# Mixer of a state-space layer: norms of two units together, the out projection one tile per unit, the dt tail batch by batch

## The edit

- The norms of two units share one root and one reciprocal. Four small matmuls put the sums of both units, each cut into two pieces of 129 tokens, on four blocks of 32 partitions. The root and the reciprocal then go over 129 columns. The result is written to DRAM, one row per block, and read back to all partitions by two transfers. This is done in the odd units; both normalisations follow in the next even unit.
- The out projection makes one tile in each of the units 3, 4, 5 and 6, in place of two in units 2 and 3. The high and low parts are formed for two units at a time, in units 7, 0, 1 and 2. The buffer of y holds eight units, not four.
- B is kept dense (one SiLU over 128 partitions, not four over 32), and C times B uses 32 rows of the array.
- The dt of the last token is loaded for each batch, not for all batches ahead of the mixer.
- The residual is loaded, added and stored by tiles; the loads and stores of the weight pieces that POOL adds up for the feed-forward layer change their places.

```diff
-    STEP = 5 * GROUPS + 8
+    STEP = 45
+    FIRST = (8, 12, 16, 20, 25, 29, 34, 38)
+    LATER = (0, 4, 9, 13, 19, 24, 30, 35)
+    def sums(b, g):
+        return g % 2 == 1 and not (static(b) and b == 0 and g == 1)
+    def settles(b, g):
+        return g % 2 == 0 and not (static(b) and b == 0 and g < 4)
+    def duo(b, g):
+        return 4 * b + (g - 3) // 2
+    def out_tile(b, g):
+        return g - 3 if 3 <= g <= 6 and not (static(b) and b == 0) else None
+    def splits(b, g):
+        if g == GROUPS - 1:
+            return 8 * b
+        return 8 * (b - 1) + 2 + 2 * g if g < 3 and not (static(b) and b == 0) else None
...
+            def broadcast_rs(b, k):
+                count = 8 * b + (2 * k + 1)
+                sp.wait_ge(normed, count)
+                sp.wait_ge(rs_done, count)
+                sp.dma_start(scratch["rs"], sd[0:P:32, :]).then_inc(rs_out, 16)
+                sp.wait_ge(rs_out, 64 * b + 16 * (k + 1))
+                rows = scratch["rs"].rearrange("(e h) n -> h e n", h=2)
+                sp.dma_start(rs[:, :, 0:L1], rows[0].partition_broadcast(P)).then_inc(rs_in, 16)
+                sp.dma_start(rs[:, :, L1:L], rows[1][:, 1:L1].partition_broadcast(P)).then_inc(rs_in, 16)
...
-                nc.tensor.matmul(pi[q][:, 0:L], ones_g[:, :], sq[:, 0, :], start=True, stop=True).then_inc(tile_full, 1)
+                for e in range(2):
+                    for h in range(2):
+                        rows = slice(32 * (2 * e + h), 32 * (2 * e + h) + 32)
+                        ins = nc.tensor.matmul(pi[q][rows, 0:L1], ones_g[:, :], sq[:, e, P * h:P * h + L1],
+                                               start=True, stop=True)
+                ins.then_inc(tile_full, count)
...
-                        nc.tensor.matmul(pg[:, 0:L], bz[:, g // 4, g % 4, 0:P], cs[:, g // 4, :], start=True, stop=True)
+                        of = slice(SD * (g % 4), SD * (g % 4) + SD)
+                        nc.tensor.matmul(pg[:, 0:L], bs[of, g // 4, 0:P], cs[of, g // 4, :],
+                                         start=True, stop=True, tile_position=(SD * (g % 4), 0))
...
-                        if Mamba.out_half(b, g) is not None:
-                            out_project(tile + Mamba.OUT, q + Mamba.OUT, b - 1, Mamba.out_half(b, g))
+                        if Mamba.out_tile(b, g) is not None:
+                            out_project(tile + Mamba.out(b, g), (q + Mamba.out(b, g)) % PB, b - 1, Mamba.out_tile(b, g))
...
-                for r in range(4):
-                    rows = slice(SD * r, SD * r + SD)
-                    ins = A(bz[rows, :, r, :], acc[rows, 1, :, :], ACT.Silu)
-                ins.then_inc(activated, 1)
+                A(bs[:, :, :], acc[:, 1, :, :], ACT.Silu).then_inc(activated, 1)
...
-                A(sd[:, :], pi[q % PB][:, 0:L], ACT.Sqrt, bias=eps[:, 0:1]).then_inc(tile_free, 1)
+                A(sd[:, :], pi[q % PB][:, 0:L1], ACT.Sqrt, bias=eps[:, 0:1]).then_inc(tile_free, count)
...
+                    if split is not None:
+                        for e in range(2):
+                            high(split + e, (2 + 2 * g) % 8 + e if g < 3 else e)
...
-                nc.vector.reciprocal(rs[:, :], sd[:, :]).then_inc(rs_done, 1)
+                nc.vector.reciprocal(sd[:, :], sd[:, :]).then_inc(rs_done, 2)
...
-                    if not Mamba.starts(b, g):
-                        normalise(u - 2, (g - 2) % 4)
                     if not (static(b) and b == 0 and g == 0):
-                        sum_squares(u - 1)
+                        sum_squares(u - 1, (g - 1) % 2)
+                    if Mamba.settles(b, g):
+                        w = Mamba.duo(b, g - 1)
+                        normalise(u - 4, (g - 4) % 8, w)
+                        normalise(u - 3, (g - 3) % 8, w)
```

More of the change, by code:

```diff
@@ L717, in norm, with tiles, out @@
         return 0 if g == GROUPS - 1 else 2
-    OUT = 5
     @staticmethod
-    def out_half(b, g):
-        return g - 2 if g in (2, 3) and not (static(b) and b == 0) else None
+    def tiles(g):
+        return 2 if g == GROUPS - 1 else 1
+    @staticmethod
+    def duo(b, g):
+        return 4 * b + (g - 3) // 2
+    @staticmethod
+    def out(b, g):
+        return 5 if g % 2 else 4
+    @staticmethod
+    def out_tile(b, g):
+        return g - 3 if 3 <= g <= 6 and not (static(b) and b == 0) else None
+    @staticmethod
+    def splits(b, g):
+        if g == GROUPS - 1:
+            return 8 * b
+        return 8 * (b - 1) + 2 + 2 * g if g < 3 and not (static(b) and b == 0) else None
     @staticmethod
@@ L773, in mamba_phase @@
         small_in, consts, setup = sem("small_in"), sem("consts"), sem("setup")
-        xn_in, h_in, h1_out = sem("xn_in"), sem("h_in"), sem("h1_out")
+        xn_in = sem("xn_in")
+        h_in, h1_out = ([sem(f"{x}{i}") for i in range(2)] for x in ("h_in", "h1_out"))
         ident_there = sem("ident_there")
@@ L815, in _, with load_h, store_h1, load_tail @@
             decays(0, 0, 0, 0)
[L817 to L825, removed]
+            def load_h(b, j):
+                if not (static(b) and b == 0 and j < 2):
+                    sp.wait_ge(h1_done, 4 * b + j - 1)
+                sp.dma_start(hb[:, j % 2, :], scratch["h"][b][:, j, :]).then_inc(h_in[j % 2], 16)
+            def store_h1(b, j):
+                sp.wait_ge(h1_done, 4 * b + j + 1)
+                sp.dma_start(scratch["h1"][b][:, j, :], h1[:, j % 2, :]).then_inc(h1_out[j % 2], 16)
+            def load_tail(b):
+                if not (static(b) and b == 0):
+                    sp.wait_ge(tailw_done, 2 * b)
+                sp.dma_start(tail_dt[:, :], scratch["dt_tail"].rearrange("b h o -> b (h o)")[b].partition_broadcast(P)
+                             ).then_inc(tail_in, 16)
+            load_tail(0)
             def piece(b, j):
@@ L849, in batch @@
                             load_h(b - 1, 0)
[L850 to L854, removed]
+                            load_h(b - 1, 1)
+                    if g == 1 and not (static(b) and b == 0):
+                        store_piece(b - 1, 2)
+                    if 4 <= g <= 7 and not (static(b) and b == 0):
+                        store_h1(b - 1, g - 4)
+                        if g < 6:
+                            load_h(b - 1, g - 2)
+                    if g == 2 and not last(b):
+                        load_tail(b + 1)
                     if g == GROUPS - 1 and not last(b):
@@ L865, in batch @@
                             decays(u + 1, b + 1, 0, 0)
+                    if Mamba.sums(b, g):
+                        broadcast_rs(b, Mamba.duo(0, g))
                     if g in store_at:
[L867 to L870, removed]
+                        store_piece(b, store_at[g])
+                    for j in load_at.get(g, ()):
+                        load_piece(b, j)
             batches(sp, batch)
[L873 to L878, removed]
+            store_piece(NB - 1, 2)
+            broadcast_rs(NB, -1)
+            load_h(NB - 1, 0)
+            load_h(NB - 1, 1)
+            for j in range(KT):
+                store_h1(NB - 1, j)
+                if j < 2:
+                    load_h(NB - 1, j + 2)
+            for j in range(2):
+                sp.wait_ge(h1_out[j], 16 * 2 * NB)
             for j in range(3):
@@ L981, in sums @@
                     def sums():
-                        if not Mamba.starts(b, g):
-                            norm(tile + nt, (q + nt) % PB, u - 2)
+                        if Mamba.sums(b, g):
+                            norm(tile + nt, (q + nt) % PB, Mamba.duo(b, g), Mamba.tiles(g))
                     def previous():
@@ L993, in batch @@
                             pe.wait_ge(xn_in, 16 * (b + 2))
-                            project_bc(tile + 1, q + 1)
+                            project_bc(tile + 2, q + 2)
                             project_x(tile + x, q + x, 0)
@@ L1001, in batch @@
                         project_z(tile + z, q + z, g + 1)
-                        if Mamba.out_half(b, g) is not None:
-                            out_project(tile + Mamba.OUT, q + Mamba.OUT, b - 1, Mamba.out_half(b, g))
+                        if Mamba.out_tile(b, g) is not None:
+                            out_project(tile + Mamba.out(b, g), (q + Mamba.out(b, g)) % PB, b - 1, Mamba.out_tile(b, g))
             batches(pe, batch)
-            end = Mamba.base(NB - 1, 7) + 1
+            end = Mamba.base(NB - 1, 7) + 2
             heads(UNITS - 1, 1)
[L1008 to L1011, removed]
+            norm(end, end % PB, UNITS // 2 - 1, 1)
+            for j in range(KT):
+                out_project(end + 1 + j, (end + 1 + j) % PB, NB - 1, j)
         @block.scalar
@@ L1069, in pair_bc, with deviation @@
                 project_pair(tile + 2 * j, q + 2 * j, 10 * b + j, ZT + 2 * (1 - j), j)
[L1071 to L1074, removed]
-                A(sd[:, :], pi[q % PB][:, 0:L], ACT.Sqrt, bias=eps[:, 0:1]).then_inc(tile_free, 1)
```

(134 more changed lines are left out.)

118 lines of the change are left out of this document (51 added, 67 removed).

## The computation

```python
zxbcdt = (hidden_states @ W_in + b_in) * mup_vector      # 512 -> z 2048, x 2048, B 256, C 256, dt 32
xBC = silu(causal_conv4(x, B, C) + conv_b)
dt = softplus(dt + dt_bias)
a = exp(dt * -exp(A_log))                                 # 32 heads of 64, 8 groups of 4 heads, state 32
db = dt * x * Bh
states = associative_scan(combine, (a, db), axis=1)       # s[t] = a[t] * s[t-1] + db[t]
y = einsum('blhps,blhs->blhp', states, Ch) + D * x
y = y * silu(z)
yg = y.reshape(Bb, Ll, 8, 256)
var = mean(yg * yg, axis=-1)
y = yg * rsqrt(var + EPS) * norm_w                        # one norm per group and token
return y @ W_out + b_out                                  # 2048 -> 512
```

## Where the time went without the edit

| what | value |
|---|---|
| median of three (lowest, highest) | 3448.49 us (3448.34, 3449.27) |
| the profiled execution: its time, its span | 3445.98 us, 3444.4 us |
| busy over the span: PE, DVE, ACT, POOL | 84%, 64%, 47%, 31% |
| of 1400 to 1500 us, inside the mixer: PE, DVE, ACT, POOL busy | 86.90, 78.47, 61.38, 42.80 us |
| granted TensorE clock there | 0.97 |
| DVE in the mixer, one instruction: convolution step, scan, weighing | 526, 931, 1754 ns |
| ACT in the mixer: each of the two table loads of a unit | 1283 ns |
| a load of decays from DRAM, from issue to landing, median | 4.2 us |

### Its profile

How to read it: one execution, slowest core, us unless ns; L and a number is a source line. 1 busy time by engine, 2 the same in 40 slices (tenths; PEclk the granted TensorE clock), 3 DMA queues, 4 the chain that set the end, 5 groups by cost and what they waited for, 6 DMA issues and landing times. The chain is left out here.

```text
span 3444.4 us, 63959 instructions
## 1 busy us (share of the span) xinstructions
PE 2909.2 (84%) x23688; PEld 2433.9 (71%) x23688; DVE 2194.3 (64%) x3306; ACT 1602.7 (47%) x2771; POOL 1080.0 (31%) x1242
## 2 busy tenths in 40 slices
PE   0665648998889888988898889967999999999999
PEld 0663436777677767776777677744888888888888
DVE  7875869888877887778777878845323322322331
ACT  2113537666766575657565756635322322322231
POOL 3552305544344434444444344431001000000000
PEclk9999879999999999999999999978999999999999
DMA  2047522222222222222222222223000000000000
GB/s 56 0 64 200 193 58 91 94 81 87 84 84 84 84 90 78 92 75 90 78 94 74 90 78 99 83 82 113 13 14 26 14 14 26 13 14 26 13 14 13
DMA packets 86299, 230.21 MB, mean 67 GB/s; under 512 B 10400, under 2 KB 28320, under 8 KB 85792
## 3 DMA queue, kind: packets, MB, share of 16 engines
q1 hardware_dynamic: 83744, 217.92, 19.7%
q10 hardware_dynamic: 2304, 8.42, 0.7%
HBM read 179.25 MB, written 47.06 MB: 66 GB/s over the span
## 5 line engine op out<-in xcount | busy, mean ns | idle before, releaser
L888 PE MATMUL m_pi<-m_xn,w_hi 128*128 128x257 f16 x4608 | 799.5, 278 | 50.8 <-ACT m_acc L1024 33.3
L888 PE MATMUL m_pi<-m_xn,w_lo 128*128 128x257 f16 x2304 | 636.4, 276 | 0.0
L888 PEld LDWEIGHTS m_pi<-m_xn,w_hi 128*128 128x128 f16 x4608 | 444.7, 99 | 142.8 <-ACT m_acc L1024 42.0
L1186 DVE SCALAR_TENSOR_TENSOR m_acc<-m_xb,m_cw,m_acc 128x257 f32<-128x257 f32 x960 | 438.7, 526 | 98.5 <-ACT m_acc L1024 98.4
L1204 DVE TENSOR_TENSOR_SCAN m_dec<-m_dec,m_ident 128x386 f32<-128x386 f32 x512 | 444.5, 930 | 63.1 <-DMA m_dec<-scratch_a 62.2
L1625 ACT ACTIVATE f_sg<-f_pg,ws_ug 128x257 f32<-128x257 f32 x256 | 122.1, 477 | 734.1 <-PE f_pg L1540 733.9
L1677 DVE SCALAR_TENSOR_TENSOR f_mid<-f_pu,ws_ug,f_sg 128x257 f32<-128x257 f32 x256 | 124.3, 485 | 442.9 <-PE f_pu L1540 442.9
L1540 PE MATMUL f_pg<-f_x,ug_hi 128*128 128x257 f16 x2048 | 357.2, 275 | 16.9 <-issue 10.0
L1540 PE MATMUL f_pu<-f_x,ug_hi 128*128 128x257 f16 x2048 | 357.9, 275 | 0.0
L1294 POOL TENSOR_TENSOR m_tailx<-m_xs,m_tailw 128x2 f32<-128x2 f32 x128 | 24.5, 191 | 883.4 <-DVE m_yg L1237 792.0
L888 PE MATMUL m_pi<-m_yn_hi,o_hi 128*128 128x257 f16 x1024 | 282.6, 276 | 5.5 <-POOL m_yn_lo L1312 5.5
(11 more groups left out here) (223 smaller groups left out, 6115.8 us busy)
## 6 DMA issues: line engine op xcount, KB each, us to landing
m_dec<-scratch_a SPq DMA_DIRECT2D x128, 772.0 KB, 4.2
p_wst<-in_W_in SPq DMA_DIRECT2D x16, 576.0 KB, 5.2
p_hb<-scratch_h SPq DMA_DIRECT2D x16, 514.0 KB, 6.0
scratch_xn<-p_xsp ACTq DMA_DIRECT2D x16, 514.0 KB, 4.4
m_xn<-scratch_xn SPq DMA_DIRECT2D x16, 514.0 KB, 4.3
m_hb<-scratch_h SPq DMA_DIRECT2D x32, 257.0 KB, 4.0
scratch_h<-m_h SPq DMA_DIRECT2D x32, 257.0 KB, 3.1
f_h<-scratch_h SPq DMA_DIRECT2D x16, 514.0 KB, 4.3
```

The lines of the kernel that those rows point to most:

```text
L888: ins = nc.tensor.matmul(dst, w(k), x(k), start=k == 0 and m == 0, stop=k == k_tiles - 1 and m == 2)
L1186: STT(out=acc[:, slot, j, :], in0=xb[:, slot, j, k:k + L], scalar=cw[:, c + j, k:k + 1], in1=acc[:, slot, j, :], op0=ALU.mult, op1=ALU.add ...
```

## Expected

TensorE and VectorE were taken to limit the mixer by turns; a batch falls from 114.3 to 104.9 us, with about 0.5 taken back. About 9 us over 16 batches saves 145 us: 3303 us, between 3260 and 3352.

## Measured

Run time went down by 0.61%.

The kernel after takes 3427.61 us (median of 16, 3421.43 to 3442.68) against 3448.86 us before it on the same chips: ratio 0.9939, with an interval of 0.9929 to 0.9948. That is 21 us faster. Forecast were 3303 us and at least 3260 and at most 3352, so the direction was right and the size was far off. One of the 16 runs before took 4378.03 us where the others took 3440.66 to 3457.30; the interval goes by the fast runs alone.

The account below looks back on a forecast made before the run.

Parts of the forecast that it names:

- The sum: Mixer batch: TensorE's 101.6 us of work plus 3.3 us waiting gives 104.9 us; about 9 us saved over 16 batches.
- the trip through DRAM: Root's way in the mixer: two transfers of about 4 us, should be hidden; if exposed, about 3560 us; slower 0.05.
- 104.9: Mixer batch after the change: 101.6 us of TensorE work plus 3.3 us of waiting, before the ScalarE allowance.
- about 0.5 given back for ScalarE: Mixer: about 0.5 taken back where ScalarE must wait for two normalisations in one unit.
- 145 were forecast: Whole mixer: about 9 us a batch over 16 batches saves 145 us.
- held its work at 101.6 us before and after: TensorE in a mixer batch: 114.3 us less 12.7 of waiting is 101.6 us of work, kept after the change.
- its idle time fall, from 12.7 to 3.3: TensorE in a mixer batch: waits 12.7 us before; after, four units without out tile wait 0.8 each, 3.3 us.
- 11.5 us a unit against TensorE's 9.4: Mixer units, without out projection and B and C: VectorE needs 11.5 us, TensorE 9.4, a difference of 2.1.
- six times the difference: Six mixer units without out projection, 2.1 us each, give 12.6 us, taken as the 12.7 TensorE waits.
- put down to the convolution: TensorE's 12.7 us of waiting a mixer batch: mostly for the convolution on VectorE and the activation behind it.
- VectorE's relief shortens the units without out projection: Mixer: reciprocals fall from 14.0 to about 3.5 us a batch, VectorE to 10.2 a unit, cutting TensorE's waits to 3.3.
- what ScalarE was spared: ScalarE in the mixer: four table load pairs and three narrow SiLUs saved, claimed to be off the path.

## Review

### Why the prediction was right about the direction and wrong about the size

**The main cause: a load that the prediction did not look at.** The sum went through TensorE, VectorE, ScalarE and POOL, and took SyncE's queue for granted but for the trip through DRAM. The change also cut the residual's transfers into tiles and put the last store of them ahead of the next batch's input in the same queue. SyncE then waited for a tile of the out projection to pass through ScalarE and POOL before it issued a load that depended on none of them, and TensorE waited 27.8 us in 9 batches for it. With the load put ahead of the store, and nothing else moved, the kernel took 3358.5 us, 69 us less than the changed kernel and 91 less than the old one (ratio 0.974, 0.9724 to 0.9756). Of the 124 us by which the changed kernel missed the forecast of 3303, these are 69. A batch took 105.7 us, 4.9 less than the 110.6 of the kernel after, where the prediction had worked out 104.9, or 105.4 with about 0.5 given back for ScalarE. The other 55 us were missing with the load in its place too: in the profiled executions the mixer was 105.1 us shorter than in the old kernel from the first projection to the last, where 145 were forecast, its end took 12.8 us longer and the feed-forward layer 6.2.

**What the wait cost beyond itself: the clock.** Each batch idled for 3.1 us at the load, but got 4.9 us shorter without it. The views by stretch of the old kernel, of the changed one and of the one with the load in its place (us of the stretch, busy us of PE, PEld, DVE, ACT and POOL, granted clock, DMA share, GB/s) show where it went:

```profile
1000.00:2000.00 1000.00, 872.01 (x7272) 718.21 (x7270) 814.30 (x1184) 631.20 (x1060) 445.01 (x581) 0.96 0.25 84
```

```profile
1000.00:2000.00 1000.00, 914.45 (x7742) 738.21 (x7740) 750.81 (x1217) 516.67 (x926) 463.81 (x616) 0.95 0.33 98
```

```profile
1000.00:2000.00 1000.00, 923.31 (x7990) 747.40 (x7987) 784.49 (x1279) 536.17 (x971) 484.03 (x641) 0.98 0.34 100
```

With batches of 113.4, 110.6 and 105.7 us, TensorE was busy for about 98.9, 101.1 and 97.6 us of a batch and idle for 14.5, 9.5 and 8.1. The prediction held its work at 101.6 us before and after, and had only its idle time fall, from 12.7 to 3.3. In fact the idle time fell by 5.0 and the busy time rose by 2.2; without the wait at the load the busy time was 3.5 us less, at a granted clock of 0.98 against 0.95, and the idle time 1.4 less.

Behind the wait of 2.90 us the projection matmuls took 0.42 us instead of 0.27. These stretches of the kernel after show two stretches of lower clock at one border of batches; the second, from 1365 to 1370 us, comes behind a wait of 1.95 us for m_tailp.

```profile
1350.00:1355.00 5.00, 5.00 (x35) 3.88 (x34) 0.00 (x0) 2.28 (x7) 0.00 (x0) 0.73 0.33 106
1355.00:1360.00 5.00, 5.00 (x48) 4.39 (x46) 4.86 (x12) 4.34 (x10) 0.81 (x1) 1.00 0.33 75
...
1365.00:1370.00 5.00, 5.00 (x30) 3.57 (x29) 4.69 (x5) 2.00 (x4) 4.38 (x6) 0.66 0.00 0
```

In 5 us with full clock TensorE starts 48 matmuls, in 5 us with a granted clock of 0.66 it starts 30. The prediction had no term for this. With 24 useless matmuls in the place of the wait, and the load as late as before, the kernel took 3394.1 us, 34 less. In the profiled executions 15.5 us of it lie in the mixer, where the clock behind the wait is what the edit changed; 8.9 lie in the feed-forward layer, where another wait went away, and 4.4 ahead of the mixer. The Trainium skill, page "TensorE: Matmul & The Clock Gate", section "Loop structure matters more than you think", says that a long wait for a transfer ahead of every matmul takes the clock down and that the matmul behind it runs cold; here the trace agrees, 0.42 against 0.27 us behind a wait of 2.90 us.

**VectorE was not the limit it was taken for.** The prediction divided VectorE's work evenly, found 11.5 us a unit against TensorE's 9.4, and saw that six times the difference gave the 12.7 us that TensorE waited in a batch. The match was chance. The evenly divided work was itself too large, 97.6 us a batch where VectorE was busy for 814.3 of 1000 us, 93.1 a batch: the prediction took two of VectorE's waits off the batch and left the others in as work, the one for the decays' load above all (waits of the old kernel, 1000 to 2000 us).

```profile
DVE m_dec L1204 <- DMA m_dec<-scratch_a: 32.6, 18, 3.9
```

Of TensorE's 12.7 us of waiting, 51.1 / 8.75 = 5.8 us stood at the first product of a batch with "issue" as its releaser, no engine; they were put down to the convolution. With the reciprocal cut to 64 columns in the old kernel, which takes the same 10 us a batch off VectorE and leaves the norm out of the other columns, the kernel took 3424.2 us, 1.7 us less a batch. With 10 us of reciprocals put back on VectorE in the kernel with the load ahead of the store it took 3401.4 us against 3358.5, 3.2 us a batch more. The step "VectorE's relief shortens the units without out projection" was to bring 9.4 us a batch; it brought 1.7 in the old order and 3.2 in the new one.

**The wait without a releaser hangs on the loop's jump.** TensorE's wait at the first product of a batch was 5.1 to 6.0 us in each of the twelve batches of the old kernel that it reaches by a jump back to the start of its loop, and 2.0 to 2.2 us in the three that it reaches without one (the second and the last, written out, and the loop's first pass), with the same work. With 64 tiny matmuls ahead of the loop and the loop itself unchanged it was 2.3 to 2.8 us in all twelve, with operands as its releasers. The kernel after has 1.7 to 2.3 us there as well, so part of what TensorE stopped waiting for probably comes from where its loop happens to lie; the changed kernel was not run with its loop in another place. In time it is small: the shifted kernel took 3439.8 us against 3450.8, a ratio of 0.9973. The Trainium skill, page "Runtime: NRT & Kernel Launch", section "Instruction fetch mechanics", says that a taken branch out of what has been fetched stalls until its target has come. The trace agrees with a stall: in the old kernel the product's operand m_tailp was there at 1370.75 and the product began at 1374.24, 3.5 us later (timeline of the old kernel); with the 64 matmuls ahead it began 0.4 us after its operand (at 1366.24, behind 1365.80). That it is instructions being fetched is argued from this and not shown.

```profile
1370.58 0.17 DVE L1218 TENSOR_TENSOR m_tailp<-m_bz,m_cs 128x8 f32<-128x8 f32 x1
...
1374.24 0.59 PE L965 MATMUL m_pg<-m_tailp,m_ones 128*128 128x8 f32 x2 [5.56 <-issue]
```

The feed-forward layer has waits without a releaser too. Five more of them, 10.6 us in all, came in with the changed kernel, whose feed-forward layer takes 7.7 us longer with the layer's own work unchanged; the prediction had no term for that.

**The trip through DRAM was hidden, as forecast, but not at the end.** Without its write and two reads the kernel took 3423.6 us (ratio 0.9911 to 0.9944, which overlaps the 0.9929 to 0.9948 of the changed kernel), and POOL never idled before its normalisation (0.0 us in 1000). In the last batch nothing follows that could hide them, nor the low parts of y, which now come in pairs. The timelines of TensorE at the end of the mixer, first of the kernel before and then after, show the first out tile of the last batch beginning 26.6 us after the last projection (at 2256.0), and now 40.5 us after it (at 2218.4). The prediction had no term for the end; 12.8 us were lost there to the start of the feed-forward layer, 6.5 of them by the trip, as the kernel without it shows (137.6 us against 144.1).

```profile
2275.91 1.23 PE L929 MATMUL m_pi<-m_sq,m_ones_g 128*128 128x257 f32 x2 [4.37 <-POOL m_sq L1308]
2282.63 0.40 PE L888 MATMUL m_pi<-m_yn_hi,o_hi 128*128 128x257 f16 x1 [5.50 <-POOL m_yn_lo L1312]
```

```profile
2240.22 0.66 PE L989 MATMUL m_pi<-m_sq,m_ones_g 128*32 128x129 f32 x8 [10.50 <-POOL m_sq L1367]
2258.92 0.40 PE L945 MATMUL m_pi<-m_yn_hi,o_hi 128*128 128x257 f16 x1 [18.04 <-POOL m_yn_lo L1371]
```

**What stays open.** With the load in its place a batch is 7.7 us shorter than in the old kernel. 3.2 us of that are VectorE's relief. The other 4.5 us were not split. Candidates are the even spread of the out projection, the cheaper sums of squares (42.8 us of TensorE in 8.75 batches before, 4.9 each; 15.5 us in 9.04 after, 1.7 each), which the prediction left out of TensorE's work, the loop's place, and what ScalarE was spared; these were not run one by one. So the agreement of 105.7 with 105.4 does not bear out the sum's own terms; that they meet is luck.

### What to carry to other kernels

Read the program of the queue that issues the transfers as one reads an engine's: an in-order queue turns every wait in it into a wait of all that stands behind it, and the load with the nearest deadline belongs ahead of a store that nothing waits for soon. A wait with no releaser in the profile need not be the work of a slow engine; take it out of the sum before the rest is matched to a model, and test such a model by relieving the one engine alone (here 10 us of work less gave 1.7). Price a wait of TensorE at more than its own length where the clock falls behind it, and price the end of a pipeline by itself: what is hidden in every batch stands open in the last.

### What the runs showed of the hardware that was not expected

- Useless matmuls in a wait of 2.9 us made the kernel faster, 3394.1 us against 3427.6; 15.5 us of it lie in the mixer.
- After a wait of as little as 1.95 us for m_tailp the granted clock was 0.66 from 1365 to 1370 us; the projections that it slowed did not need what was waited for.
- The same loop, entered from another place in the program, lost 3 us of waiting at each jump. Yet the kernel won only 11 us by it, and its times spread from 3427 to 3454 us.
- Waits of about 2 us without a releaser came or went in the unchanged feed-forward layer when only the program ahead of it was changed: 10.6 us in the changed kernel, none at f_pu in the old one or with 24 matmuls more.
- Four matmuls to four blocks of 32 columns of the array, 129 columns each, start close behind each other: eight records of 288 ns on average (each product leaves two) fit in 15.5 / 36 = 0.43 us. By an estimate from these two figures, (0.43 - 0.29) / 7, they start 0.02 us apart; projection matmuls of 257 columns start about 0.1 us apart (48 in 5 us).
